# A row of transposed matrix blocks from a transposed input column and a broadcast gate row, with fp32 work regrouped

### What does this kernel compute?

```python
h = jnp.maximum(_layernorm(x, axis=-1), 0.0)     # x: 16 x 512 x 128
x0 = h
h = jnp.einsum('bnd,ed->bne', h, fc_in_w) + fc_in_b
alph = sigmoid(alpha_train)[:, None]             # 512 x 1
w_eff = w * clip(d, 0, 1) @ w.T
for _ in range(8):                               # dt = 1/8
    ax = jnp.einsum('nm,bmd->bnd', adj_mx, h)    # adj_mx: 512 x 512
    f = alph * 0.5 * (ax - h) + h @ w_eff - h + x0
    h = h + dt * f
return x + h
```

### What does the change do?

The last block row of LT is no longer transposed by TensorE. The host also hands in the last 128 columns of adj, transposed, as adj_column3T. TensorE transposes the gate (128 x 4 to 4 x 128), ScalarE copies it out, and it is stored to DRAM and read back as one row of 512 broadcast to all partitions. VectorE multiplies, adds the diagonal block, and takes the low part; ScalarE takes the high part. On TensorE the transposes of L[1] and L[2] now stand together, and so do the transposes of x0, the bias rows, fr(1) and first_s, which moves ahead of l2_last. The orders on ScalarE and VectorE follow.

```diff
-FILL_R = (5, 5, 1)
+FILL_R = (3, 5, 1)
...
             sp.dma_start(b_rows[:], fc_b.partition_broadcast(P)).then_inc(b_in, 16)
+            sp.dma_start(adj_column3T_sb[:], adj_column3T).then_inc(column3T_in, 16)
+            sp.wait_ge(gateT_set, 1)
+            sp.dma_start(gate_kept, gateT[:]).then_inc(gateT_kept, 16)
+            sp.wait_ge(gateT_kept, 16)
+            sp.dma_start(gate_row[:], gate_kept.rearrange("t d -> (t d)").partition_broadcast(P)).then_inc(gate_row_in, 16)
             sp.wait_ge(b_rowsT_set, 1)
...
             l_column(0)
+            act.wait_ge(gateT_done, 1)
+            nc.scalar.activation(gateT[:], ps_acc[0][0:T, 0:P], ACT.Copy).then_inc(gateT_set, 1)
...
-            lt_high(1)
+            l_column(2)
+            l_row(2)
             act.wait_ge(R_done, 4)
             nc.scalar.activation(R[:, 5:9, :], ps_tp[1][:], ACT.Copy).then_inc(R_set, 1)
-            l_column(2)
-            l_row(2)
+            lt_high(1)
...
-            lt_high(3)
...
+            x0T_whole(0)
             b_rows_whole()
-            x0T_whole(0)
-            x0T_high(0)
+            act.wait_ge(LT3_chain, 2)
+            nc.scalar.activation(LT_hi[:, T - 1, :], LT3[:], ACT.Copy).then_inc(LT_hi_set, 1)
             x0T_whole(1)
-            x0T_high(1)
             x0_high(0)
             x0_high(1)
+            x0T_high(0)
             l2_high(0)
+            first_s_high(0)
             l2_high(1)
-            first_s_high(0)
+            x0T_high(1)
...
+            pe.wait_ge(gate_set, 1)
+            pe.wait_ge(ident_set, 1)
+            nc.tensor.transpose(ps_acc[0][0:T, 0:P], gate[:], ident[:]).then_inc(gateT_done, 1)
             powers_of_r(1, 1, 1, 1)
...
             l2_high_part(0)
+            l2_low_transposed(0)
             transpose_l(1)
-            l2_low_parts(0)
             transpose_l(2)
-            l2_high_part(1)
-            l2_low_parts(1)
-            transpose_l(3)
-            l2_high_part(2)
-            l2_low_parts(2)
+            l2_low_part(0)
+            for k in range(1, T - 1):
+                l2_high_part(k)
+                l2_low_transposed(k)
+                l2_low_part(k)
+            transpose_x0(0)
+            b_power_rows()
             fr(1)
-            b_power_rows()
-            transpose_x0(0)
             transpose_x0(1)
+            first_s(0)
+            first_s(1)
             l2_last(0)
             l2_last(1)
             l2_last(2)
             l2_last(3)
-            first_s(0)
-            first_s(1)
             make_z(0)
...
+            statistics(1).then_inc(ln_chain, 1)
             lt_low(1)
-            statistics(1).then_inc(ln_chain, 1)
             l_low(1)
             make_l(3)
-            dve.wait_ge(dt_ident_set, 1)
-            dve.wait_ge(R_set, 3)
-            add_fr(0)
             lt_low(2)
             l_low(2)
             dve.wait_ge(std_set, 1)
             nc.vector.reciprocal(rstd0[:], std[:]).then_inc(ln_chain, 1)
+            dve.wait_ge(dt_ident_set, 1)
+            dve.wait_ge(R_set, 3)
+            add_fr(0)
             b_times_r(1, GIANT)
-            lt_low(3)
             dve.wait_ge(ln_chain, 11)
             normalize(0)
-            l_low(3)
+            dve.wait_ge(column3T_in, 16)
+            dve.wait_ge(gate_row_in, 16)
+            nc.vector.tensor_tensor(LT3[:], adj_column3T_sb[:], gate_row[:], ALU.mult).then_inc(LT3_chain, 1)
+            dve.wait_ge(LT3_chain, 1)
+            nc.vector.tensor_tensor(LT3[:, (T - 1) * P:], LT3[:, (T - 1) * P:], diag_blocks[:, T - 1, :],
+                                    ALU.add).then_inc(LT3_chain, 1)
             dve.wait_ge(R_set, 4)
             add_c(in_turn(r_terms(0, 2), r_terms(1, 2), r_terms(2, 2)))
             add_fr(1)
+            l_low(3)
+            dve.wait_ge(LT_hi_set, T)
+            lo_part(LT_lo[:, T - 1, :], LT3[:], LT_hi[:, T - 1, :]).then_inc(LT_lo_set, 1)
             add_c(in_turn(r_terms(4, 7), r_terms(0, 4)[2:]))
+            x0_low(0)
+            first_s(0)
+            x0_low(1)
+            add_c(r_terms(0, 5)[4:] + r_terms(6, 7))
+            l2_low(0)
+            first_s(1)
             x0T_low(0)
-            add_c(r_terms(0, 5)[4:] + r_terms(6, 7))
+            l2_low(1)
+            first_s_low(0)
             x0T_low(1)
-            x0_low(0)
-            x0_low(1)
-            l2_low(0)
-            first_s(0)
-            l2_low(1)
-            first_s(1)
             l2_low(2)
-            first_s_low(0)
             first_s_low(1)
             l2_low(3)
...
+        "adj_column3T": np.ascontiguousarray(adj[:, (T - 1) * P:].T),
```

More of the change, by code:

```diff
@@ L49, in shell_blocks, with build @@
     return [[(r, s) for r in range(s, t_count)] + [(s, c) for c in range(s + 1, t_count)] for s in range(t_count)]
-def build(nc, x0_rows, x1_rows, adj_column0, adj_row0, adj_shell1, adj_shell2, adj_shell3, columns, matrices, fc_b, out):
+def build(nc, x0_rows, x1_rows, adj_column0, adj_row0, adj_shell1, adj_shell2, adj_shell3, adj_column3T, columns, matrices, fc_b, out):
     x_rows, adj_shells = [x0_rows, x1_rows], [None, adj_shell1, adj_shell2, adj_shell3]
@@ L125, in build @@
         y = sb("y", [P, T, NB, D])
+        adj_column3T_sb, gate_row, LT3 = sb("adj_column3T_sb", [P, N]), sb("gate_row", [P, N]), sb("LT3", [P, N])
+        gateT = sb("gateT", [T, P])
         ps_acc = banks("ps_acc", T)
@@ L163, in build @@
         y_set, stored = sem("y_set"), sem("stored")
+        column3T_in, gateT_done, gateT_set, gateT_kept, gate_row_in, LT3_chain = (
+            sem(n) for n in ("column3T_in", "gateT_done", "gateT_set", "gateT_kept", "gate_row_in", "LT3_chain"))
+        gate_kept = nc.dram_tensor("gate_kept", [T, P], F32, kind="Internal").ap()
         b_kept = nc.dram_tensor("b_kept", [2, GIANT, P], F32, kind="Internal").ap()
@@ L404, in l2_high_part, with l2_low_transposed @@
                 pe.wait_ge(L_hi_set, k + 1)
+                if k == 0:
+                    pe.wait_ge(gateT_set, 1)
                 for m in range(T):
                     nc.tensor.matmul(ps_acc[m][:], L_hi[:, k, m, :], LT_hi[:, k, :], start=(k == 0), stop=False)
-            def l2_low_parts(k):
+            def l2_low_transposed(k):
                 pe.wait_ge(LT_lo_set, k + 1)
@@ L411, in l2_low_parts, with l2_low_part @@
                     nc.tensor.matmul(ps_acc[m][:], L_hi[:, k, m, :], LT_lo[:, k, :], start=False, stop=False)
+            def l2_low_part(k):
                 pe.wait_ge(L_lo_set, k + 1)
@@ L424, in transpose_x0 @@
                 pe.wait_ge(normed_sets[b], 1)
-                pe.wait_ge(LT_lo_set, 3 + b)
+                pe.wait_ge(LT_lo_set, 3)
                 for t in range(T):
@@ L445, in first_s @@
                 pe.wait_ge(C_chain, FR_READ[b])
-                if b == 0:
-                    pe.wait_ge(b_rowsT_set, 1)
+                pe.wait_ge(b_rowsT_set, 1)
                 for t in range(T):
```

### Where does the old version spend its time?

How to read it: one execution, slowest core, us unless ns; L and a number is a source line. 1 busy time by engine, 2 the same in 40 slices (tenths; PEclk the granted TensorE clock), 3 DMA queues, 4 the chain that set the end, 5 groups by cost and what they waited for, 6 DMA issues and landing times.

```text
span 67.2 us, 1140 instructions; the slowest of 8 cores (66.3 to 67.2 us)
## 1 busy us (share of the span) xinstructions
PE 63.6 (95%) x401; PEld 54.9 (82%) x401; DVE 49.4 (74%) x139; ACT 27.1 (40%) x61; POOL 9.6 (14%) x36
## 2 busy tenths in 40 slices
PE   4999999999999999999999999999999999999940
PEld 4978558878848799888999888878899999999930
DVE  0156597998999999999999917998792870890550
ACT  5482675973955993960603000221120630440000
POOL 4353000186500000000000000443040000000000
PEclk9999999999999999999999999999999999999999
DMA  0959970000000092000000000000000000000053
GB/s 0 127 144 258 300 254 12 0 0 10 5 0 2 6 217 95 0 0 0 0 10 0 0 0 0 0 0 0 0 0 0 0 10 0 0 0 0 0 202 110
DMA packets 2177, 2.96 MB, mean 44 GB/s; under 512 B 244, under 2 KB 1532, under 8 KB 2172
## 3 DMA queue, kind: packets, MB, share of 16 engines
q1 hardware_dynamic: 2172, 2.89, 16.2%
HBM read 2.36 MB, written 0.53 MB: 43 GB/s over the span
## 4 chain that ended last, share of the span: by engine, by line
PE 91%; DMA 3%; DVE 1%; issue 0%
PE ps_acc L366 11%; PE ps_acc L365 11%; PE ps_acc L364 11%; PE ps_tp L366 6%; PE ps_tp L364 5%; PE ps_tp L365 5%; PE ps_acc L406 4%; PE ps_acc L411 4%; PE ps_acc L414 4%; PE ps_st L366 4%; PE ps_tp L375 4%; PE ps_st L364 4%; PE ps_st L365 4%; DMA cols<-columns 3%; PE ps_tp L449 3%; PE ps_st L398 3%
## 5 line engine op out<-in xcount | busy, mean ns | idle before, releaser
L304 ACT ACTIVATE S_hi<-S 128x256 fp32r<-128x256 f32 x12 | 5.0, 419 | 18.9 <-DVE S L666 18.9
L364 PE MATMUL ps_acc<-S_hi,L2T_hi 128*128 128x256 f32 x32 | 8.8, 276 | 0.0
L365 PE MATMUL ps_acc<-S_lo,L2T_hi 128*128 128x256 f32 x32 | 8.8, 276 | 0.0
L366 PE MATMUL ps_acc<-S_hi,L2T_lo 128*128 128x256 f32 x32 | 8.8, 276 | 0.0
L567 DVE TENSOR_TENSOR S_lo<-S,S_hi 128x256 fp32r<-128x256 f32 (+1 forms) x14 | 6.9, 508 | 0.3 <-ACT S_hi L304 0.2
L238 POOL TENSOR_TENSOR xq<-q,xs 128x256 f32<-128x256 f32 x4 | 3.0, 740 | 28.9 <-DVE q L656 28.9
L365 PEld LDWEIGHTS ps_acc<-S_lo,L2T_hi 128*128 128x128 f32 x32 | 6.0, 188 | 0.0
L364 PEld LDWEIGHTS ps_acc<-S_hi,L2T_hi 128*128 128x128 f32 x32 | 6.0, 188 | 0.0
L366 PEld LDWEIGHTS ps_acc<-S_hi,L2T_lo 128*128 128x128 f32 x32 | 6.0, 188 | 0.0
L690 DVE SCALAR_TENSOR_TENSOR C<-R,C 128x128 f32<-128x128 f32 x25 | 5.7, 289 | 0.1
L370 PE MATMUL ps_acc<-warm 128*128 128x128 bf16 x33 | 4.2, 310 | 1.0 <-DVE warm L709 1.0
(11 more groups left out here) (150 smaller groups left out, 164.0 us busy)
## 6 DMA issues: line engine op xcount, KB each, us to landing
xs<-x_rows SPq DMA_DIRECT2D x2, 256.0 KB, 6.0
G<-b_kept SPq DMA_DIRECT2D x1, 512.0 KB, 4.3
out<-y SPq DMA_DIRECT2D x4, 128.0 KB, 1.8
adj_sb<-adj_shell SPq DMA_DIRECT2D x1, 320.0 KB, 5.8
adj_sb<-adj_column SPq DMA_DIRECT2D x1, 256.0 KB, 4.1
adj_sb<-adj_row SPq DMA_DIRECT2D x1, 192.0 KB, 4.4
adj_sb<-adj_shell SPq DMA_DIRECT2D x1, 192.0 KB, 6.0
mats<-matrices SPq DMA_DIRECT2D x1, 128.0 KB, 4.6
```

The lines of the kernel that those rows point to most:

```text
L304: nc.scalar.activation(S_hi[(s + 1) % 2][:, t], S[:, t], ACT.Copy).then_inc(S_hi_set, 1)
L364: nc.tensor.matmul(o, a[0], b[0], start=start, stop=False)
L365: nc.tensor.matmul(o, a[0], b[1], start=False, stop=False)
L366: return nc.tensor.matmul(o, a[1], b[0], start=False, stop=stop)
```

### How fast was the old version?

| | before |
| --- | --- |
| time, median of 3 runs | 69.11 us (68.73 to 70.0) |
| the profiled execution's own time | 68.97 us |
| its span on the slowest core | 67.2 us |
| TensorE (PE) busy | 63.6 us, 95% |
| VectorE (DVE) busy | 49.4 us, 74% |
| ScalarE (ACT) busy | 27.1 us, 40% |
| GpSimd (POOL) busy | 9.6 us, 14% |
| chain that ended last | PE 91%, DMA 3%, DVE 1% |

### What did the forecast say?

TensorE was taken to bound the kernel: about 0.65 us saved there, VectorE's some 0.95 us of added work giving part back, so 0.45 us off 69.11 gave 68.65 us, range 68.0 to 69.3.

### Did it help?

New time over old: 1.0198, so slower.

The changed kernel takes 70.25 us (median of 5 runs, 69.84 to 70.82) against 69.11 us (68.73 to 70.51, 5 runs). The ratio is 1.0198 with a 95% interval of 1.0118 to 1.0278: it is slower, by 1.2 to 2.8%. The ratio leaves out two of the five runs before, 70.0 and 70.51 us, as runs in a slower state; the other three have a mean of 68.93 us. The profiled execution took 69.84 us (before 68.97), its span is 68.0 us (before 67.2).

A forecast was written before the change was run, and what follows sets the result against it.

The forecast's parts named there:

- TensorE is without idle time, so less work there shortens the run, as long as the operands come in time: TensorE's rows where the change acts: they follow without idle time, so dropped work can shorten the run; about 0.65 us saved.
- the row of transposes was put at 0.35: On TensorE, one block row of four transposes goes; such a group takes 0.35 us.
- Each return from fp32 work costs 0.10 us, three fewer save 0.30: On TensorE, the first product group after fp32 work takes about 0.10 us longer; six returns become three, saving 0.30 us.
- VectorE gains 0.95 us of work: On VectorE, a 128x512 product, about 0.69 us, and a 128x128 addition, at most half that, add some 0.95 us.
- VectorE's idle 0.43 us ahead of LT_lo (a low part of L transposed) may close: On VectorE ahead of LT_lo, part of the idle 0.43 us may close, since the second statistics move there.
- the slack of 1.09 us: On VectorE, the fourth L2T_lo ends at 30.40 us and the first step starts at 31.49, 1.09 us later.
- The step starts 0.3 to 0.6 us earlier, and VectorE sets when: First step: it can start 0.3 to 0.6 us earlier, with VectorE, not TensorE, setting when; 0.45 us taken off.
- A wait costs its length: At the first step, VectorE sets the start, and only the shift of that start was priced, 0.45 us off.
- The strongest way to the other side: the gate row comes late: Gate row's store and broadcast read: landing 2 us late stalls VectorE, then TensorE, about 70.7 us; slower by over 2%: 0.05.

### Why was the prediction wrong?

The main cause: the change makes VectorE the engine that decides when the first step may start. TensorE waits there for the fourth low part of L squared, and the wait costs more than its length: on part of the cores the 256-column products of the steps then start 118 ns apart in place of 113, so that steps 1 to 3 take 17.12 us and not 16.52, and the slowest core sets the time. Moving five VectorE additions out of the way, and nothing else, took the wait away on all cores and brought the changed kernel from 70.25 to 69.43 us (ratios to the kernel before of 1.0198 and 1.0112, whose 95% intervals overlap); a wait of the same kind put into the kernel before, with nothing else of the change, raised it by 1% (1.0065 to 1.0141), with three of eight cores at 17.12 us. What is left, 69.43 against 68.9 us for the kernel before, run beside it, is read from the traces only. With the additions moved, the fp32 stage with l2_last (the last block row of the square) takes 7.26 us on the mean of the cores (before 6.89) and step 0 5.65 (5.46), while the stage of the first three block rows, where the gain was to be, takes 9.85 (10.00).

Point by point:

- *TensorE is without idle time, so less work there shortens the run, as long as the operands come in time.* The first half held for the block of transposes: on the cores that wait for nothing the stage of the first three block rows fell from 10.03 us (core 2 before) to 9.52 (core 0 after), 0.51 us, where the row of transposes was put at 0.35. The condition failed: on four cores the transposes of x0 then waited 0.18 to 0.55 us for VectorE's normalized rows, and the mean gain of the stage is 0.22. In a second trace of the same changed kernel five cores waited 0.39 to 0.74 us there, and the stage took 10.03 us on the mean: no gain. On three of the first four cores VectorE itself had stood 0.62 to 0.63 us for ScalarE's square root ahead of the normalization, against 0.33 on every core before; what causes this is not shown.
- *Each return from fp32 work costs 0.10 us, three fewer save 0.30.* This step failed. After the change eight transposes stand together and take 0.79 us, and the group behind them 1.01 in place of 0.92: 0.88 in all. Before, twice 0.35 and twice 0.10 made 0.90. So the 0.10 behind a group of transposes belongs to the transposes (0.11 us each, gathered or not), and gathering them gave 0.02. The transposes of x0, now in two parts, take 0.53 and 0.44 us against 0.85 for the eight together.
- *VectorE gains 0.95 us of work.* Right: product and addition take 0.92 (17.64 to 18.56).
- *VectorE's idle 0.43 us ahead of LT_lo (a low part of L transposed) may close.* It did not: 0.51 on core 0. The forecast hung on it: without it the slack of 1.09 us less 0.95 us of new work leaves 0.14, not the 0.3 to 0.6 us by which the step was to start earlier. VectorE got a new idle time of 0.19 to 0.61 us besides, ahead of the sums with fr(1), because that product moved behind the first transposes of x0, which themselves need VectorE's normalized rows.
- *The step starts 0.3 to 0.6 us earlier, and VectorE sets when.* VectorE does set when, but the stages ahead of the step add up to 0.47 us later (0.05 - 0.22 + 0.39 + 0.25). Of this, 0.20 us is a wait of l2_last for the last low part of L transposed (first_s takes 1.90 us in place of 1.70, and the next product starts at 22.58, right after LT_lo ends at 22.52), and 0.25 comes in Z = L x0, the stage ahead of the step: TensorE stands about 0.35 us at its end, and without the wait it is 0.10 us shorter than before (5.49 us against 5.59), as the fp32 products of first_s no longer stand right ahead of it.
- *A wait costs its length.* The prediction let VectorE set the start of the step and priced that as the start alone. This step failed too. A core with the wider spacing loses 0.27 us in step 0 and 0.60 in steps 1 to 3 on top of the wait.
- *The strongest way to the other side: the gate row comes late.* It did not: on core 0 it was issued at 11.6 us, took 3.1 us to land (part 6 of the page after), and VectorE used it at 17.64 without waiting; on the core where it came latest it landed at 17.17 and was used at 18.10. The time ended slower, near the 70.7 us of that sentence, by another way: that the two numbers are close is luck.

Where that started 223 to 228 ns ahead of its product, a whole 512-column product early, none of 24 cores had the wider spacing past step 0 (16 of them had it in step 0 and lost it); where it was held to 31 ns, or to 125 to 141 ns while extra products kept TensorE at work, 16 of 32 did. That the held load causes it is the reading that fits all seven traces; how it would do so is not shown, as the spacing of steps 1 to 3 shows only 48 products of 512 columns later. In the narrow spacing each weight load leads its product by 110 ns, in the wide one by 114. The Trainium skill, page "TensorE: Matmul & The Clock Gate", section "Back-to-back issue gap", says that in a stream of weight loads and matmuls the spacing is set by both, pipelined through a reorder window; the traces agree in so far as the lead of the loads (110 or 114 ns) and the spacing of the products (113 or 118 ns) change together.

Open: why a held load ends in the one spacing on some cores and in the other on the rest, and why step 0 takes 5.65 us on all cores where the wait was taken away or filled with three products, against 5.46 before. No run isolates either.

### What carries over to other kernels?

Before moving work from a full engine to another, follow the chain of the other engine in order up to the point where the first waits for it: here a slack of 1.09 us (on two other cores only 0.62 and 0.67) was the whole budget, and 0.92 us of work with one shifted dependency used it up. Where work moves forward in an engine's order, ask also whether its operands can come earlier: on four and five of the cores those of the transposes of x0 did not. A wait can cost more than its length, as here, where the stream behind it kept a wider spacing on part of the cores; compare the same stage core by core, not only on the slowest one. A short time lost behind a group of instructions is a switch cost only if it shrinks when such groups are put together.

### What did the runs show of the hardware?

In these traces TensorE shows two lasting spacings for the same stream of weight loads of 128x128 and fp32r products of 128x256: 113 and 118 ns between starts, both without gaps and at a granted clock of 1.00. After a held first weight load, 18 of 32 cores have the wide one in the 48 products of step 0, and 16 of these have it again in the 144 products of steps 1 to 3, behind 48 products of 512 columns that take 11.15 or 11.16 us. With the load free to start 223 ns ahead, the wide spacing of step 0 (5.65 us) was gone in steps 1 to 3 on all 16 cores of two kernels. Keeping TensorE's products going does not prevent it: with two extra products and a lead of 125 to 141 ns five of eight cores kept it.
